# A graph and mixer layer on one core: residual sum in the edge stage, routing groups in another order, output gathers four blocks ahead

## The chip, the core and the metric

The kernel runs on one NeuronCore of a Trainium2 chip. The number that counts is the device time of one execution in microseconds (us). The engines are TensorE (PE, with its weight loads as PEld), VectorE (DVE), ScalarE (ACT), GpSimd (POOL) and SyncE (SP, which only issues DMAs here). Each engine works through its own queue in order, and the engines wait for each other by semaphores.

## What is computed

`x` is 6250 nodes by 256 features; there are 206,250 edges, sorted by destination. The layer is a graph attention, a linear attention mixer with a feed-forward part, and a mixture of six experts of which each node uses two:

```python
xn = _layernorm(x, axis=-1)
x = x + _L0_gnn_ref(xn, ...) + _L0_mix_ref(xn[None], ...)[0]
x = x + _L0_ffn_ref(_layernorm(x, axis=-1)[None], ...)[0]
# _L0_gnn_ref: returns h + elu(segment_sum(feat[src] * alpha, dst) + bias)
# _L0_mix_ref: ends in x = _layernorm(x + ff, ln2_g, ln2_b)
# _L0_ffn_ref: two experts of six for each row
expert_logits = jax.nn.softmax(rh @ router_w2 + router_b2, axis=-1)
top_w, top_i = jax.lax.top_k(expert_logits, TOP_K)
routing_weights = jax.nn.softmax(top_w, axis=-1)
h1 = relu(features @ expert_w1 + expert_b1); h2 = relu(h1 @ expert_w2 + expert_b2)
combined = jnp.sum(sel * routing_weights[..., None], axis=2)
```

So the rows that enter the router are `x + xn + elu(...) + mixer`. With elu(v) = max(v,0) + min(exp(v),1) - 1 this is the sum of `x + xn - 1`, the mixer's result and two elementwise terms.

## The kernel before

The nodes are 50 blocks of 125 rows (`NT`, `P`). The program is written by hand, one queue per engine, and four stages follow one another.

**Node stage**: layer norm, features, and tables. `xn` is stored in DRAM as `xn_d`.

**Edge stage**: 428 batches of four groups of 128 edges. For each batch POOL issues four indirect DMAs (`gather`, L659) that fetch source rows into the ring `G` of four batches. DVE, ACT and PE compute edge weights, multiply them in, and sum by destination into `acc`. Beside the second part of the batches runs the mixer: one node block in each pass of six batches, its steps spread over four passes. The last step is `result` (L1367), which puts the mixer's second layer norm into `ob`; SP stores it to `base_d` (`store_base`, L547).

**Routing stage**: ten groups (`AR`) of five blocks (`AU`). For one group g, in the order of the dependencies:

- `load_base` (SP, L568) loads `x`, `xn` and the mixer's rows into `mx`, `mq`, `mb`. `rows_in` (DVE, L1427) sums the three to `mt` in two operations (L1429, L1431) and divides the edge sums by their weights into `mg` (L1433, L1436).
- `elu_exp` (ACT, L928) takes the exponential `me`; `rows_sum` (DVE, L1439) adds everything into `acc` and takes mean and variance; `row_scales` (L1458) the reciprocal deviation; `norm_rows` (ACT, L942) the normed rows `fr`.
- PE transposes them (L1957), and computes the router's hidden layer (L1966) and its logits (L1974), with ACT in between (L950, L955).
- `logits_low` (DVE, L1465) and `top_two` (L1476) pick the two experts; `ranks` (PE, L1978) counts the rows of each expert that came before; `positions` (DVE, L1510) turns this into list positions.
- The lists themselves are one matrix product per block and choice (`add_to_lists`, PE, L1995) of two one-hot tiles: `hotb` from DVE (`one_hot_slots`, L1537, ten of 128 columns a group) and `hota` from POOL (`one_hot_places`, L689, ten of 300 columns a group). Each has one buffer, so tile n of a group waits until PE has read tile n of the group before.

On DVE the queue holds for each g: `rows_in(g+1)`, `logits_low(g)`, `rows_sum(g+1)`, `top_two(g)`, `row_scales(g+1)`, the routing weights, `positions(g)`, `one_hot_slots(g)`. PE's queue holds transposes, router, `ranks(g)`, then `add_to_lists(g-1)`. Ahead of the first group DVE also splits the experts' last bias into three bf16 parts on three partitions (`e3p`, `e3h`, `e3m`, `e3r`, seven operations on 1536 columns) and makes `x3l`, the low part of the experts' last weights (128 by 3072).

**Expert stage**: 54 tiles of 256 rows go through three layers. **Output stage**: for each of the 50 blocks POOL issues two indirect gathers from `y_d` (`gather_outputs`, L715, L719) into `zy`, DVE adds the two with their shares (L1684, L1686) into `oz`, and SP stores `oz`. `zy` and `oz` have two buffers, so block m waits for the sums of block m-2.

## Time and profile before

| | us |
|---|---|
| median of 3 runs | 3078.54 |
| lowest, highest | 3077.06, 3082.56 |
| profiled execution, its own time | 3084.2 |
| span of the profile | 3082.4 |
| PE, DVE, ACT, POOL busy | 2467.9, 2287.1, 1404.4, 2032.1 |

The busy times are averages over stages with different limits. The span starts with the first instruction and ends with the last; times in the rows below are microseconds from its start.

### The profile page before, as it was taken

Reading aid. Unit: us, or ns where it says so; the run is one execution under the profiler, and the core shown is the slowest. Engines: PE = TensorE matmul, PEld = TensorE weight load, DVE = VectorE, ACT = ScalarE, POOL = GpSimd, SP = SyncE. Lnnn points to the kernel's source line nnn. Section 1 sums busy time; section 2 is a strip of 40 time slices with the busy share of each in tenths; the row PEclk is TensorE's granted clock in tenths of the full one; section 3 lists DMA queues with packets and bytes.
Section 4 is the critical chain, followed back from the end, with each engine's and each line's share of the span. In section 5 each row is a group of like instructions: output and inputs, shape, how many; then the busy total and the mean of one; then the engine's idle time right before and its main releaser. Section 6 shows DMA issues by size and latency. Waiting matters only on the chain.

```text
span 3082.4 us, 69757 instructions
## 1 busy us (share of the span) xinstructions
PE 2467.9 (80%) x17568; PEld 1956.7 (63%) x17569; DVE 2287.1 (74%) x6805; ACT 1404.4 (46%) x4026; POOL 2032.1 (66%) x2050
## 2 busy tenths in 40 slices
PE   5688888888999999999999999999864555999800
PEld 4566666666777777777777777777643444999700
DVE  6577777777888888888888888888758775777532
ACT  3333333335455554545555454555423332888611
POOL 1377777777777777777777777777753776333265
PEclk8798888889999999999999999999965777999955
DMA  8644444434444444444444444444434341666444
GB/s 212 198 126 127 124 129 143 126 108 115 123 118 120 119 119 119 119 120 119 120 119 119 119 119 119 118 121 116 110 102 103 98 100 45 191 189 188 144 125 117
DMA packets 239539, 390.40 MB, mean 127 GB/s; under 512 B 48643, under 2 KB 177319, under 8 KB 239467
## 3 DMA queue, kind: packets, MB, share of 16 engines
q0 software_dynamic: 92832, 257.12, 30.8%
q1 hardware_dynamic: 133535, 119.52, 13.7%
q10 hardware_dynamic: 13100, 12.90, 1.6%
q8 instruction: 33, 0.54, 0.1%
q14 instruction: 39, 0.32, 0.0%
HBM read 336.71 MB, written 52.66 MB: 126 GB/s over the span
## 4 chain that ended last, share of the span: by engine, by line
PE 37%; POOL 18%; issue 17%; DVE 13%; DMA 10%; ACT 2%; DVEq 1%; ACTq 1%; POOLq 0%; SPq 0%
POOL G L659 17%; PE bank L1807 12%; DMA G<-feat_d,idx 6%; PE bank L2032 5%; PE bank L2049 3%; PE bank L1832 2%; DMA zy<-y_d,place 2%; PE bank L1995 2%; PE bank L1908 1%; PE bank L1764 1%; PE bank L1839 1%; PE bank L1777 1%; DVE acc L1205 1%; PE bank L1719 1%; PE bank L1901 1%
## 5 line engine op out<-in xcount | busy, mean ns | idle before, releaser
L659 POOL DMA_INDIRECT G<-feat_d,idx x1712 | 1628.2, 951 | 530.5 <-issue 477.6
L1807 PE MATMUL bank<-G,S 128*125 128x260 f32 x3424 | 943.1, 418 | 79.2 <-DVE acc L1205 61.7
L1807 PEld LDWEIGHTS bank<-G,S 128*125 128x125 f32 x3424 | 641.3, 201 | 236.6 <-DVE acc L1205 112.3
L784 ACT ACTIVATE ST<-bank 125x512 bf16<-125x512 bf16 x428 | 255.6, 597 | 938.2 <-PE bank L1764 930.8
L1232 DVE TENSOR_TENSOR G<-G,bank 128x1024 f32<-128x1024 f32 x428 | 520.0, 1215 | 67.7 <-ACT bank L796 40.3
L1205 DVE TENSOR_TENSOR acc<-bank,acc 125x260 f32 x858 | 365.7, 426 | 106.0 <-PE bank L1807 46.4
L1192 DVE TENSOR_SCALAR S<-iota,dstt 128x125 bf16<-128x125 f32 x1712 | 404.5, 312 | 2.4 <-issue 0.3
L1777 PEld LDWEIGHTS bank<-nodep,ST 125*128 125x128 bf16 x5136 | 217.6, 97 | 103.5 <-issue 35.1
L788 ACT ACTIVATE S<-S 128x500 f32<-128x500 bf16 x428 | 259.2, 606 | 0.3 <-issue 0.2
L689 POOL TENSOR_SCALAR hota<-col,over,toki 125x300 f32<-125x300 f32 x100 | 176.0, 1774 | 121.0 <-DVE over L1527 121.0
L1777 PE MATMUL bank<-nodep,ST 125*128 x5136 | 234.7, 168 | 7.3 <-issue 4.0
L701 POOL DMA_INDIRECT rt<-f_d,pidx x108 | 111.1, 1028 | 184.0 <-DVE pidx L1614 163.2
L1219 DVE TENSOR_TENSOR arg<-G,bank 128x16 f32<-128x16 f32 x428 | 72.0, 168 | 199.1 <-DMA G<-feat_d,idx 194.0
L1901 PE MATMUL bank<-yT,w 128*128 128x125 f32 x1600 | 203.7, 281 | 0.0
L1764 PEld LDWEIGHTS bank<-ident,S 128*125 128x125 bf16 x1712 | 156.7, 144 | 73.1 <-issue 65.0
L1908 PE MATMUL bank<-w,hT 128*125 128x256 f32 x800 | 197.5, 390 | 0.0
L1764 PE MATMUL bank<-ident,S 128*125 128x128 bf16 x1712 | 182.9, 232 | 11.5 <-DVE G L1232 6.6
L1901 PEld LDWEIGHTS bank<-yT,w 128*128 128x128 f32 x1600 | 187.2, 192 | 0.0
L719 POOL DMA_INDIRECT zy<-y_d,place x100 | 94.5, 945 | 88.9 <-DVE oz L1686 39.0
L1908 PEld LDWEIGHTS bank<-w,hT 128*125 128x125 f32 x800 | 141.9, 187 | 16.9
L796 ACT ACTIVATE bank<-arg 128x16 f32<-128x16 f32 x428 | 79.3, 185 | 149.5 <-DVE arg L1225 147.4
L1839 PE MATMUL bank<-vb,kb 125*128 125x129 f32 x200 | 43.4, 349 | 92.2 <-DVE kb L1286 92.2
(272 smaller groups left out, 3979.5 us busy)
## 6 DMA issues: line engine op xcount, KB each, us to landing
wr<-in_L_ffn_expert_w SPq DMA_DIRECT2D x108, 256.0 KB, 2.9
G<-feat_d,idx POOLq DMA_INDIRECT x1712
y_d<-yo SPq DMA_DIRECT2D x54, 256.0 KB
xm<-xT_d SPq DMA_DIRECT2D x100, 125.0 KB
xT_d<-xT ACTq DMA_DIRECT2D x10, 625.0 KB, 5.9
feat_d<-fe ACTq DMA_DIRECT2D x10, 568.8 KB
xin<-in_x SPq DMA_DIRECT2D x10, 560.0 KB
xn_d<-xn SPq DMA_DIRECT2D x10, 560.0 KB
```

Source lines behind the costliest of these rows:

```text
L659: pool.indirect_dma_start(G[:, j, :], None, feat_d, bass.IndirectOffsetOnAxis(ap=idx[:, j:j + 1], axis=0)).then_inc(s_g[bt], 16)
L689: pool.tensor_scalar(hota[:, n, :], col[0:P, :], over[:, v, 0, u, r:r + 1], toki[0:P, g * AU + u:g * AU + u + 1], ALU.is_equal, ALU.mult). ...
L784: act.activation(ST[0:P, par, :], turned[0:P, 0:BATCH * TE], ACT.Copy).then_inc(s_ste, 1)
L788: act.activation(S[:, ring, :, :], S16[:, ring, :, :], ACT.Copy).then_inc(s_Sf, 1)
L1192: last = dve.tensor_scalar(S16[:, ring, j, :], iota[:, :], columns[:, j:j + 1], None, ALU.is_equal)
L1205: dve.tensor_tensor(acc[:, ds(at_sum, ROW)], bank[2 + q][0:P, 0:ROW], acc[:, ds(at_sum, ROW)], ALU.add).then_inc(s_acc, 1)
L1232: dve.tensor_tensor(features, features, weights.unsqueeze(3).to_broadcast([128, BATCH, H, HD]), ALU.mult).then_inc(s_msg, 1)
L1764: last = pe.transpose(turned[0:P, j * TE:(j + 1) * TE], S16[:, ring, j, :], ident16[:, :])
L1777: last = pe.matmul(bank[1][:, j * 2 * H:(j + 1) * 2 * H], ST[0:P, par, j * TE:(j + 1) * TE], nodep[:, part, ds(at_node, 2 * H)], start=(pa ...
L1807: done = pe.matmul(bank[2 + q][0:P, 0:ROW], S[:, bt, j, :], G[:, bt * BATCH + j, :], start=(u == 0), stop=(u == PAIR - 1))
L1901: last = pe.matmul(bank[6 + half][:, c4 * P:(c4 + 1) * P], w1[:, c, f:f + 128], yT[:, c, :], start=(c == 0), stop=(c == 1))
L1908: last = pe.matmul(bank[6][0:P, 0:D], hT[:, f, :], w2[:, f, :], start=(f == 0), stop=False)
```

## The change

- `result` gets two more operations: `xa = x - 1 + xn` and `ob = ob + xa`. SP loads `x` and `xn` of a block into `xa` (`load_sums`, four DMAs for each block). `rows_in` loses L1429 and L1431, `load_base` loads only `mb`, in two buffers, and the wait for it moves to `rows_sum`.
- On DVE `rows_sum(g+1)` stands ahead of `logits_low(g)`, and `one_hot_slots` of a group comes one group later, ahead of `positions`. On ACT `elu_exp(g+1)` stands ahead of the copies of the transposes.
- For the last group six of the ten `hota` tiles are made by DVE, four by POOL.
- The bias is split on 96 partitions of 16 columns at the start of the mixer, and goes through DRAM to its three rows. `x3l` is computed by POOL.
- `zy` and `oz` have four buffers; block m waits for the sums of block m-4.

```diff
+            def load_sums(m):
+                past(sp, s_o, m)
+                for c, of in enumerate((x, xn_d)):
+                    rows_dma(sp, xa[:, c, :], of[ds(m * P, P), :], s_xs)
+
             load_xm(0)
             load_xr(0)
+            load_sums(0)
...
+                load_sums(i + 1)
             load_xr(NT - 1)
             for m in range(NT - 4, NT):
                 store_base(m)
+                if m + 1 < NT:
+                    load_sums(m + 1)
+            sp.wait_ge(q_split, 1)
+            sp.dma_start(e3_d.rearrange("r (p n) -> p r n", p=96), e3s[:, :, :]).then_inc(q_e3, 16)
+            sp.wait_ge(q_e3, 16)
+            sp.dma_start(e316[:, :], e3_d[:, :]).then_inc(q_e3, 16)
             sp.wait_ge(s_os, 32 * NT)
 
 
             def load_base(g):
-                past(sp, q_fr, g)
-                for to, of in ((mx, x), (mq, xn_d), (mb, base_d)):
-                    rows_dma(sp, to, blocks_of(of, g, P), q_ld)
+                past(sp, q_xf, g - 1)
+                rows_dma(sp, mb[:, g % 2, :, :], blocks_of(base_d, g, P), q_ld[g % 2])
...
+            load_base(1)
             for g in range(AR):
-                if g + 1 < AR:
+                if 0 < g and g + 1 < AR:
                     load_base(g + 1)
...
-            def store_out(m, v):
+            def store_out(m, c):
                 sp.wait_ge(p_o, TILES + m + 1)
-                rows_dma(sp, out[ds(m * P, P), :], oz[:, v, :], p_ys[v])
-
-            with sp.Fori(0, NT // 2) as i:
-                for v in range(2):
-                    store_out(i * 2 + v, v)
-            for v in range(2):
-                sp.wait_ge(p_ys[v], 16 * (TILES // 2) + 32 * (NT // 2))
+                rows_dma(sp, out[ds(m * P, P), :], oz[:, c, :], (p_ys + q_fo)[c])
+
+            for m in range(NT):
+                store_out(m, m % 4)
...
+            pool.wait_ge(q_x3h, 1)
+            pool.tensor_tensor(x3l[:, :, :, :], x3[:, :, :, :], x3h[:, :, :, :], ALU.subtract).then_inc(q_x3h, 1)
+
             def one_hot_places(g):
                 v = g % 2
                 pool.wait_ge(q_pos, 2 * g + 2)
-                for u in range(AU):
+                for u in range(AU if g + 1 < AR else 2):
...
-            def gather_outputs(m, v, free):
-                past(pool, p_o, free)
+            def gather_outputs(m, c):
+                past(pool, p_o, TILES + m - 3 if m >= 4 else 0)
                 settle(pool)
                 for r in range(2):
-                    pool.indirect_dma_start(zy[:, v, r, :], None, y_d,
+                    pool.indirect_dma_start(zy[:, c, r, :], None, y_d,
                                             bass.IndirectOffsetOnAxis(ap=place2[:, m, r:r + 1], axis=0)
-                                            ).then_inc(p_rt[v], 16)
+                                            ).then_inc(s_g[c], 16)
...
                 norm_rows(g)
+                if g + 1 < AR:
+                    elu_exp(g + 1)
                 rows_T(g)
                 router_hidden(g)
-                if g + 1 < AR:
-                    elu_exp(g + 1)
                 router_exps(g)
...
+            sch = Chain(dve, q_seen)
+            sch(dve.tensor_copy(e3s[:, 0, :], e3q[:, :]))
+            sch(dve.tensor_tensor(e3q[:, :], e3q[:, :], e3s[:, 0, :], ALU.subtract))
+            sch(dve.tensor_copy(e3s[:, 1, :], e3q[:, :]))
+            sch(dve.tensor_tensor(e3q[:, :], e3q[:, :], e3s[:, 1, :], ALU.subtract))
+            dve.tensor_copy(e3s[:, 2, :], e3q[:, :]).then_inc(q_split, 1)
...
+                dve.wait_ge(s_xs, 64 * (m + 1))
+                och.start(m * 3)
+                och.issue(dve.scalar_tensor_tensor(out=res[:, 1, :], in0=res[:, 1, :], scalar=zs[:, 18:19],
                                              in1=rows[0:P, G2, :], op0=ALU.subtract, op1=ALU.mult))
-                dve.scalar_tensor_tensor(out=ob[:, :], in0=res[:, 1, :], scalar=zs[:, 23:24],
-                                         in1=rows[0:P, E2, :], op0=ALU.mult, op1=ALU.add).then_inc(s_o, 1)
+                och(dve.scalar_tensor_tensor(out=xa[:, 0, :], in0=xa[:, 0, :], scalar=-1.0, in1=xa[:, 1, :],
+                                             op0=ALU.add, op1=ALU.add))
+                och(dve.scalar_tensor_tensor(out=ob[:, :], in0=res[:, 1, :], scalar=zs[:, 23:24],
+                                             in1=rows[0:P, E2, :], op0=ALU.mult, op1=ALU.add))
+                dve.tensor_tensor(ob[:, :], ob[:, :], xa[:, 0, :], ALU.add).then_inc(s_o, 1)
...
-                dve.wait_ge(q_ld, 96 * (g + 1))
-                mc(dve.scalar_tensor_tensor(out=mq[:, :, :], in0=mx[:, :, :], scalar=-1.0, in1=mq[:, :, :],
-                                            op0=ALU.add, op1=ALU.add))
-                dve.tensor_tensor(mt[:, :, :], mq[:, :, :], mb[:, :, :], ALU.add).then_inc(q_fr, 1)
...
+                dve.wait_ge(q_ld[v], 32 * (g // 2 + 1))
                 dve.wait_ge(q_dev, 2 * g + 1)
-                dve.wait_ge(q_fr, g + 1)
-                mc(dve.scalar_tensor_tensor(out=mt[:, :, :], in0=me[:, :, :], scalar=1.0, in1=mt[:, :, :],
+                mc(dve.scalar_tensor_tensor(out=mb[:, v, :, :], in0=me[:, :, :], scalar=1.0, in1=mb[:, v, :, :],
                                             op0=ALU.min, op1=ALU.add))
                 rows_so_far = acc[:, g * AU * ROW:(g + 1) * AU * ROW].rearrange("p (u n) -> p u n", n=ROW)
-                dve.scalar_tensor_tensor(out=rows_so_far[:, :, 0:D], in0=mg[:, :, :], scalar=0.0, in1=mt[:, :, :],
-                                         op0=ALU.max, op1=ALU.add).then_inc(q_xf, 1)
+                dve.scalar_tensor_tensor(out=rows_so_far[:, :, 0:D], in0=mg[:, :, :], scalar=0.0,
+                                         in1=mb[:, v, :, :], op0=ALU.max, op1=ALU.add).then_inc(q_xf, 1)
...
+                        if g + 1 == AR and u >= 2:
+                            dve.tensor_scalar(hota[:, n, :], col[0:P, :], over[:, v, 0, u, r:r + 1],
+                                              toki[0:P, g * AU + u:g * AU + u + 1], ALU.is_equal, ALU.mult
+                                              ).then_inc(q_slot, 1)
...
-            mc(dve.tensor_copy(e3h[:, :], e3p[:, :]))
-            mc(dve.tensor_tensor(e3r[:, :], e3p[:, :], e3h[:, :], ALU.subtract))
             row_scales(0)
-            mc(dve.tensor_copy(e3m[:, :], e3r[:, :]))
-            mc(dve.tensor_tensor(e3r[:, :], e3r[:, :], e3m[:, :], ALU.subtract))
-            mc(dve.tensor_scalar(e316[:, :], e3h[:, :], ident[0:3, 0:1], None, ALU.mult))
-            mc(dve.scalar_tensor_tensor(out=e316[:, :], in0=e3m[:, :], scalar=ident[0:3, 1:2], in1=e316[:, :],
-                                        op0=ALU.mult, op1=ALU.add))
-            dve.scalar_tensor_tensor(out=e316[:, :], in0=e3r[:, :], scalar=ident[0:3, 2:3], in1=e316[:, :],
-                                     op0=ALU.mult, op1=ALU.add).then_inc(q_e3, 1)
-            dve.wait_ge(q_x3h, 1)
-            dve.tensor_tensor(x3l[:, :, :, :], x3[:, :, :, :], x3h[:, :, :, :], ALU.subtract).then_inc(q_e3, 1)
             for g in range(AR):
                 if g + 1 < AR:
                     rows_in(g + 1)
+                    rows_sum(g + 1)
                 logits_low(g)
-                if g + 1 < AR:
-                    rows_sum(g + 1)
                 top_two(g)
                 if g + 1 < AR:
                     row_scales(g + 1)
                 routing_weights(g)
+                if g:
+                    one_hot_slots(g - 1)
                 positions(g)
-                one_hot_slots(g)
+            one_hot_slots(AR - 1)
...
+                dve.wait_ge(s_g[v], 16 * BATCH * ROUNDS + 32 * (m // 4 + 1))
+                dve.wait_ge((p_ys + q_fo)[v], (16 * (TILES // 2), 32 * (AR // 2))[v // 2] + 32 * (m // 4))
...
-                    pe.wait_ge(q_hot, at + 1)
-                    pe.wait_ge(q_slot, at + 1)
+                    late = n - 3 if g + 1 == AR and n >= 4 else 0
+                    pe.wait_ge(q_hot, min(at + 1, (AR - 1) * 2 * AU + 4))
+                    pe.wait_ge(q_slot, at + 1 + late)
```

DVE, one whole turn from the positions of a group to the next logits. In the rows below `mg` is the divided edge sum, `rk` and `over` belong to the positions, `bank,rb2r` are the logits. Before:

```order
L1523 COPY posa<-posf 125x10
L1526 CAST over<-overi 125x10
L1527 SCALAR_TENSOR_TENSOR over<-over,posf 125x10
L1537 TENSOR_SCALAR hotb<-col,over 125x128 x10
L1429 SCALAR_TENSOR_TENSOR mq<-mx,mq 125x1280
L1431 TENSOR_TENSOR mt<-mq,mb 125x1280
L1433 TENSOR_TENSOR mg<-acc 125x1280
L1436 TENSOR_TENSOR mg<-mg,rows 125x1280
L1469 TENSOR_TENSOR mw<-bank,rb2r 125x5x6
```

Now, the place where the positions begin, and then the place where they end:

```order
L1525 RECIPROCAL shares<-mw 125x5
L1526 TENSOR_TENSOR shares<-mw,shares 125x5
L1555 TENSOR_SCALAR hotb<-col,over 125x128 x10
L1531 TENSOR_TENSOR rk<-bank,cbase 125x30
L1533 TENSOR_REDUCE msum<-m 125x6
```

```order
L1544 CAST over<-overi 125x10
L1545 SCALAR_TENSOR_TENSOR over<-over,posf 125x10
L1451 TENSOR_TENSOR mg<-acc 125x1280
L1454 TENSOR_TENSOR mg<-mg,rows 125x1280
L1461 SCALAR_TENSOR_TENSOR mb<-me,mb 125x1280
L1464 SCALAR_TENSOR_TENSOR acc<-mg,mb 125x5x256
L1469 BN_STATS mw<-acc 125x6 x5
L1473 BN_AGGR mw<-mw 125x2 x5
L1487 TENSOR_TENSOR mw<-bank,rb2r 125x5x6
```

`hotb` moved ahead of the positions (and belongs to the group before), two of the wide sums are gone, and the other wide operations of the next group stand ahead of the logits.

DVE, the start of the routing stage, from the first row sums (`acc`) to the second group. Before:

```order
L1455 BN_AGGR mw<-mw 125x2 x5
L1552 CAST e3h<-e3p 3x1536
L1553 TENSOR_TENSOR e3r<-e3p,e3h 3x1536
L1461 RECIPROCAL mw<-mw 125x5
L1462 SCALAR_TENSOR_TENSOR mw<-mw 125x5
L1555 CAST e3m<-e3r 3x1536
L1556 TENSOR_TENSOR e3r<-e3r,e3m 3x1536
L1557 TENSOR_SCALAR e<-e3h,ident 3x1536
L1558 SCALAR_TENSOR_TENSOR e<-e3m,ident,e 3x1536
L1560 SCALAR_TENSOR_TENSOR e<-e3r,ident,e 3x1536
L1563 TENSOR_TENSOR x3l<-x,x3h 128x3072
L1429 SCALAR_TENSOR_TENSOR mq<-mx,mq 125x1280
```

Now:

```order
L1473 BN_AGGR mw<-mw 125x2 x5
L1479 RECIPROCAL mw<-mw 125x5
L1480 SCALAR_TENSOR_TENSOR mw<-mw 125x5
L1451 TENSOR_TENSOR mg<-acc 125x1280
L1454 TENSOR_TENSOR mg<-mg,rows 125x1280
```

The seven operations on the bias and the one on `x3l` left this place. In POOL's queue `x3l` now stands ahead of the first `hota`:

```order
L685 IOTA col 128x300
L687 AFFINE_SELECT tri<-ones 128x128
L692 TENSOR_TENSOR x3l<-x,x3h 128x3072
L701 TENSOR_SCALAR hota<-col,over,toki 125x300 x94
L713 DMA rt<-f_d,pidx 128x256 x8
```

## Rows read from the trace of the kernel before

**Rows 1.** Busy time by stretch: us, busy us and count by engine, PE clock, DMA.
```profile
core 0: us, PE busy (x) PEld busy (x) DVE busy (x) ACT busy (x) POOL busy (x), PEclk, DMA share, GB/s
...
800.00:2200.00 1400.00, 1301.57 (x10023) 1035.32 (x10022) 1148.12 (x3534) 721.28 (x2176) 1059.37 (x1118) 1.00 0.44 119
...
2298.00:2354.00 56.00, 11.68 (x54) 9.10 (x55) 42.18 (x91) 18.69 (x27) 0.85 (x5) 0.53 0.49 117
2354.00:2561.00 207.00, 112.50 (x524) 85.68 (x523) 160.57 (x537) 75.50 (x136) 148.53 (x81) 0.70 0.37 90
...
2597.00:2918.00 321.00, 303.31 (x2269) 274.46 (x2268) 223.09 (x436) 252.37 (x598) 111.26 (x109) 0.97 0.59 177
2918.00:3082.00 164.00, 0.00 (x0) 0.00 (x0) 48.52 (x100) 17.83 (x46) 94.33 (x100) 0.50 0.41 119
```

**Rows 2.** Waits, 800 to 2200: who waited for whom, us, times, longest.
```profile
POOL G L659 <- issue: 301.1, 988, 0.3
DVE arg L1219 <- DMA G<-feat_d,idx: 141.4, 173, 1.8
```

**Rows 3.** Timeline of DVE in the edge stage: start, us, operation.
```profile
1521.46 0.48 DVE L1372 SCALAR_TENSOR_TENSOR ob<-res,zs,rows 125x256 f32<-125x256 f32 x1
```

**Rows 4.** Timeline of DVE, start of the routing stage; idle before in brackets.
```profile
2299.75 0.17 DVE L1547 TENSOR_SCALAR cbase<-iota 128x6 f32<-128x6 f32 x1
...
2308.22 1.49 DVE L1429 SCALAR_TENSOR_TENSOR mq<-mx,mq 125x1280 f32<-125x1280 f32 x1 [8.30 <-DMA mb<-base_d]
...
2311.15 1.48 DVE L1433 TENSOR_TENSOR mg<-acc 125x1280 f32<-125x1280 f32 x1
...
2321.87 1.75 DVE L1553 TENSOR_TENSOR e3r<-e3p,e3h 3x1536 f32<-3x1536 f32 x1
2323.65 0.19 DVE L1461 RECIPROCAL mw<-mw 125x5 f32<-125x5 f32 x1
...
2330.93 3.34 DVE L1563 TENSOR_TENSOR x3l<-x,x3h 128x3072 fp32r<-128x3072 f32 x1
```

**Rows 5.** Timeline of PE: router of group 0, lists of group 7, transposes of group 9.
```profile
2336.09 1.25 PE L1974 MATMUL bank<-r,mrh 128*125 128x6 f32 x10 [1.03 <-ACT mrh L956]
...
2558.93 7.71 PE L1995 MATMUL bank<-hota,hotb 125*128 125x300 f32 x20
2566.47 1.23 PE L1957 MATMUL bank<-ident,fr 125*128 125x125 f32 x10
```

**Rows 6.** Timeline of DVE, routing groups 0 to 9.
```profile
2353.76 2.49 DVE L1537 TENSOR_SCALAR hotb<-col,over 125x128 f32<-125x128 f32 x10
...
2540.57 1.49 DVE L1429 SCALAR_TENSOR_TENSOR mq<-mx,mq 125x1280 f32<-125x1280 f32 x1
...
2559.11 0.19 DVE L1513 TENSOR_TENSOR rk<-bank,cbase 125x30 f32<-125x30 f32 x1 [1.58 <-PE bank L1987]
...
2573.89 0.19 DVE L1469 TENSOR_TENSOR mw<-bank,rb2r 125x30 f32<-125x30 f32 x1 [6.89 <-PE bank L1974]
```

**Rows 7.** Timeline of POOL: the one-hot tiles of groups 8 and 9.
```profile
2560.76 13.68 POOL L689 TENSOR_SCALAR hota<-col,over,toki 125x300 f32<-125x300 f32 x10 [6.73 <-DVE over L1527]
2581.78 13.98 POOL L689 TENSOR_SCALAR hota<-col,over,toki 125x300 f32<-125x300 f32 x10 [7.34 <-DVE over L1527]
```

**Rows 8.** Instructions by tile, hota and mt: count, ns min/median/max, first and last start.
```profile
L689 POOL TENSOR_SCALAR hota<-col,over,toki x100: 1362/1454/3140, 2353.9 to 2594.4; 125x300 f32<-125x300 f32 x100
...
L1431 DVE TENSOR_TENSOR mt<-mq,mb x10: 1491/1768/1769, 2309.7 to 2542.1; 125x1280 f32<-125x1280 f32 x10
```

**Rows 9.** Tile lists: its cast, and idle time of DVE before it, by releaser.
```profile
L1600 DVE CAST lists<-bank x1: 471/471/471, 2597.2 to 2597.2; 128x300 int32<-128x300 f32 x1
...
  PE bank L1995: 2.9, 1
```

**Rows 10.** Output stage: timeline of POOL, and waits from 2918 to 3082.
```profile
2932.81 0.95 POOL L719 DMA_INDIRECT zy<-y_d,place  x1 [0.30 <-issue]
...
POOL zy L719 <- DVE oz L1686: 39.0, 30, 1.7
```

More of the change, by code:

```diff
@@ L140, in gps_layer @@
     y_d = nc.dram_tensor("y_d", (TILES * TS, D), fp32, kind="Internal").ap()
+    e3_d = nc.dram_tensor("e3_d", (3, NE * D), bf16, kind="Internal").ap()
     base_d = nc.dram_tensor("base_d", (N, D), fp32, kind="Internal").ap()
@@ L144, in gps_layer @@
     dst2 = dst.rearrange("(t e) -> t e", e=PAIR * TE)
-    ctx, stage, edge, tables, early, mixer, experts, routing, split = [ExitStack() for _ in range(9)]
+    ctx, stage, edge, tables, early, mixer, experts, routing = [ExitStack() for _ in range(8)]
     with ctx:
@@ L161, in gps_layer @@
         r2 = sb("r2", [128, NE])
-        e3p = sb("e3p", [3, NE * D])
+        e3q = sb("e3q", [96, NE * D // 96])
+        e3s = sb("e3s", [96, 3, NE * D // 96], bf16)
         e316 = sb("e316", [3, NE * D], bf16)
@@ L259, in gps_layer @@
         bc = sb("bc", [128, 4, 2, 2], fp32, experts)
-        mx = sb("mx", [P, AU, D], fp32, routing)
-        mq = sb("mq", [P, AU, D], fp32, routing)
-        mb = sb("mb", [P, AU, D], fp32, routing)
-        mt = sb("mt", [P, AU, D], fp32, routing)
+        mb = sb("mb", [P, 2, AU, D], fp32, routing)
         mg = sb("mg", [P, AU, D], fp32, routing)
@@ L285, in gps_layer @@
         col = sb("col", [128, COLS], fp32, routing)
-        e3h = sb("e3h", [3, NE * D], bf16, split)
-        e3m = sb("e3m", [3, NE * D], bf16, split)
-        e3r = sb("e3r", [3, NE * D], fp32, split)
-        split.close()
         hota = sb("hota", [P, 2 * AU, COLS], fp32, routing)
@@ L404, in gps_layer @@
         q_x3h = sem("q_x3h")
-        q_ld = sem("q_ld")
+        q_ld = [sem(f"q_ld{i}") for i in range(2)]
         q_pos = sem("q_pos")
@@ L606, in _ @@
                 store_tile(tile_at(1, 0, t))
-            def store_out(m, v):
+            def store_out(m, c):
                 sp.wait_ge(p_o, TILES + m + 1)
-                rows_dma(sp, out[ds(m * P, P), :], oz[:, v, :], p_ys[v])
-            with sp.Fori(0, NT // 2) as i:
-                for v in range(2):
-                    store_out(i * 2 + v, v)
-            for v in range(2):
-                sp.wait_ge(p_ys[v], 16 * (TILES // 2) + 32 * (NT // 2))
+                rows_dma(sp, out[ds(m * P, P), :], oz[:, c, :], (p_ys + q_fo)[c])
+            for m in range(NT):
+                store_out(m, m % 4)
+            for c in range(4):
+                sp.wait_ge((p_ys + q_fo)[c], (16 * (TILES // 2), 32 * (AR // 2))[c // 2] + 32 * len(range(c, NT, 4)))
         @block.gpsimd
@@ L2058, in expert_tile @@
                 last_layer(tile_at(step, k, c - 2))
-            pe.wait_ge(q_e3, 2)
+            pe.wait_ge(q_e3, 32)
+            pe.wait_ge(q_x3h, 2)
             pe.wait_ge(q_tab, 1)
```

27 lines of the change are left out of this document (12 added, 15 removed).

## The prediction

> **What bounds the kernel now.** I read the busy time by stretch first, since the stages have different limits [rows 1]. Then I read for each stage which wait ends last.
>
> In the edge stage POOL is the clock. Its waits are 0.3 us each and at most 0.3 us, 988 of them [rows 2]: that is the pause which follows every indirect DMA, not a wait for somebody. One DMA takes 0.95 + 0.30 = 1.25 us, as the row of the output stage shows too [rows 10], and 1118 of them by 1.25 fill 1398 of the 1400 us [rows 1]. DVE is busy 1148 us there and waits 141.4 us for gathers that have not landed [rows 1, 2]. So DVE, PE and ACT have slack, and a batch costs four issues.
>
> In the routing stage groups 0 to 8 are spread over 207 us [rows 1]: from the first one-hot tiles of group 0 at 2353.76 to those of group 8 at 2560.76 [rows 6, 7], 25.9 us a group. Busy in them are DVE 160.6, POOL 148.5 and PE 112.5 us [rows 1], which is 20.1, 18.6 and 14.1 us a group. No engine is full. What repeats is a ring: DVE's logits and top two, ranks on PE, positions on DVE, lists on PE, transposes and router on PE and ACT, and then the next logits. DVE's wide row operations stand inside this ring. The last turn is the one that shows the ring without them, since after group 8 there is no next group to prepare: POOL starts at 2560.76 and at 2581.78 [rows 7], 21.0 us apart. In it DVE waited 6.89 us for PE before the logits [rows 6].
>
> The expert stage (321 us, PE busy 303) is bound by PE. In the output stage POOL is busy only 94 of 164 us [rows 1] and waits 39.0 us for DVE's sums, 30 times [rows 10].
>
> **Residual sum in the edge stage.** `result` gets two operations of 125 by 256. The neighbour of that shape and kind takes 0.48 us [rows 3], so 50 blocks by 0.96 is 48 us of DVE. The floor is zero. I take zero: a block comes once in a pass of six batches, 6 by 4 by 1.25 = 30 us, and in 30 us DVE waits 141.4 / 1400 by 30 = 3.0 us for gathers [rows 1, 2]. 0.96 fits into that. If the cover were gone it would cost 48 us at most. SP gets four more DMAs in 30 us. They stand behind the store of the block before, a whole pass ahead of their reader, and nothing urgent is queued behind them. The traffic is moved, not new. The split of the bias in 16 columns is five short operations, once, beside batches with the same slack: zero.
>
> **Start of the routing stage.** Before, DVE is ready at 2299.92, waits 8.30 us for the three loads, and starts `mg` at 2311.15 after the two sums [rows 4]. Now `mg` needs no load: 11.2 us earlier. From `mg` to the reciprocals it took 12.5 us (2311.15 to 2323.65) [rows 4], of which some 2.3 were two operations of the bias split (one is the 1.75 us of L1553) that stood ahead of them, longer than ACT's square root took. From the reciprocals PE had the logits of group 0 at 2336.09 + 1.25 = 2337.34 [rows 5], 13.7 us, and from logits to positions, with nothing of the next group between, takes 2581.78 - 2573.89 = 7.9 us [rows 6, 7]. Sum: 2299.9 + 10.2 + 13.7 + 7.9 + 0.3 for DVE's wait = 2332.0, against 2353.76: 21.8 us. The row operations of group 1, now ahead of the logits, fit into the 13.7 us of ACT and PE: DVE needs at most 10.2 us for them, its wait for ACT's exponential with them.
>
> **`x3l` on POOL.** This takes some of it back. POOL has 32 us until its first tile, so its own time is covered unless it is longer. The question is what its reads do to DVE. Rows show both directions: `hota` takes at least 1.36 and at most 3.14 us [rows 8]; the difference is 1.78, one whole `mt` (median 1.77). And `mt` takes 1.77 against 1.49 at the least [rows 8], that is 0.28 us lost to a POOL operation that reads 300 columns. `x3l` reads twice 3072. If the hold grows with what is read it is 0.28 by 20.5 = 5.7 us, and `mg` L1436 stands behind it. The ends: 0.3 us, if the two take turns; 1.4 / 300 by 3072 = 14 us, if DVE waits for all of the instruction, with 1.4 us for one `hota` (13.98 us for ten) [rows 7]. I take 5.7, nearest to what `mt` shows.
>
> The Trainium skill (SBUF — State Buffer, Who interferes with whom) says that a DVE instruction with two SBUF inputs and a GpSimd one that reads SBUF share a read interface, and the second to issue blocks until the first ends. By that rule the trace agrees on POOL's side (1.78 us longer), while on DVE's side the 0.28 us is less than a whole `hota`; the rule at its word would make the start 14 - 5.7 = 8.3 us later than my sum. The skill's GPSIMD Engine Reference (Performance versus the Vector engine) has 4497 ns for a `tensor_tensor` of 2048 columns; an estimate from it is 6.7 us for `x3l`, and the sum would then be 1 us worse. No row here shows such an instruction.
>
> **The turns of the routing stage.** The last turn is the model: 21.0 us, without DVE's row operations inside. Can the others come down to it? DVE: 20.1 less 1.49 + 1.77 for the two sums [rows 6, 8] is 16.8 us of work, plus about 1.3 us in which it waits for ACT's exponential: under 21. The wait of 1.58 us for the ranks [rows 6] is now filled by `hotb` (2.49 us for ten, without waits [rows 6]), which costs 0.9 us ahead of the positions, but PE's ring does not pass through the positions: its lists need tiles that are a turn old. POOL: 18.6, and less, since it loses time only against wide DVE operations and two of six are gone. PE's part alone is lists to transposes 7.5 us (2558.93 to 2566.47), transposes to logits 7.4 (2566.47 to 2573.89) [rows 5, 6], and 6.1 for top two and ranks. So PE's ring is late next, at 21.0. ACT's exponential now stands ahead of the copies of the transposes; it is ready when DVE's two `mg` are done, about 1 us before PE's transposes, so it costs nothing. Eight turns: 207.0 - 8 by 21.0 = 39.0 us. Last turn: 0.9 us lost by `hotb`.
>
> Bounds of a turn: 19.9 us, if PE keeps the high clock through the lists (0.70 of full speed was granted here [rows 1]) and the exponential becomes the wait; 23 us, if POOL's tiles and PE's lists lose as much to closer packing as they win.
>
> **Tail.** From POOL's last start to `lists` it took 2597.2 - 2581.78 = 15.4 us, of which DVE waited 2.9 for PE [rows 7, 9], and PE for POOL's ten tiles of 1.4 us. Four tiles are 5.6 us, and DVE's six, 0.25 us by 300 / 128 = 0.6 us each from `hotb` [rows 6], are 3.5 us on its own way. The wait goes, and the 3.5 take its place in part: 1.5 us won, between 0 and 3.
>
> **Output gathers.** 100 issues by 1.25 = 125 us. Now they take the 164 us less 8 after the last issue: 156. With four buffers a block may start when the sums of four blocks before are done, four by 2.5 = 10 us back, while issue, landing and sums take about 6 us. 31 us won. The lower end is 16, if landing slows when more gathers are open; the other end is 31, since POOL can't issue faster. DVE (48.5 us) and ACT (17.8) are far from full [rows 1].
>
> **Sum.** 21.8 - 5.7 + 39.0 - 0.9 + 1.5 + 31 = 86.7 us. The profiled execution took 3084.2 us (span 3082.4 and 1.8 around it), so its like would take 2997.5. The median is 5.7 us lower than the profiled one, so the forecast is 3078.5 - 86.7 = 2991.8, say 2992 us.
>
> **Rivals.**
> - *The ring runs faster.* POOL's subtraction and DVE take turns (+5.4), and a turn is 19.9 (+8.8): 2978 us. For it: PE idles less between lists and router, so its clock may stay up. Against: in the last turn, already without DVE's part, it was still 21.0. 22%.
> - *The routing stage gives some back.* The whole `x3l` blocks DVE (-8.3), as the page's rule has it, or turns of 23 us (-16): 3000 to 3016 us. For it: POOL's 3.14 us tile. 18%.
> - *Output gathers wait for landings* at 2.8 us a block instead of 2.5: 3007 us. For it: nothing but that four were never open here; against: the edge stage issues at 1.25 with more open. 4%.
> - *DVE's cover in the edge stage is too thin.* Some batches wait one after the other, and 10 to 48 us come on top: 3002 to 3040 us. Against: POOL's ring of four batches absorbs several us, and the sums of a batch come long before POOL asks for them. 8%.
> - *Slower than before.* The loads of `xa` stand in the edge stage's DMA queues, which move 119 GB/s there, and a gather or POOL's issue of it gets longer. It decides at 86.7 / 50 = 1.7 us a block, or 0.07 us for each of some 1200 gathers: beyond it, for example 3090 us. Against: four loads of 125 rows beside 24 gathers. 3%.
>
> My forecast holds 45%. Its own range is 2984 to 3000. The range of 8 in 10 takes the first rival and most of the second and third: 2973 to 3014. What can be told from no change here is about 0.2%, 6 us; the cases give faster 0.96, same 0.01, slower 0.03.
>
> **What would show it.** POOL's gathers in the edge stage still 1.25 us apart, and routing beginning near 2298. The first `hota` near 2338 and its starts 21 us apart; DVE's second `mg` blocked for some 6 us beside `x3l`. POOL's output gathers without waits, 125 us. Wrong would be: gathers that start late in the edge stage, turns that stay above 23 us, or a DVE that waits for `x3l` till 2315.

## The result, and the profile after

The changed kernel takes 3055.2 us (median of 4 runs, 3054.7 to 3063.2), the kernel before 3078.0 beside it: ratio 0.9929, 95% interval 0.9910 to 0.9948. It is faster by 0.7%, clear of the noise, which is 22.8 us where 86.7 were forecast, and above the range. The profiled execution took 3063.2 us (span 3061.4, 21.0 less than before).

The start of each stage, read from the timelines, shows where the 21 us come from (cbase is DVE's first small operation once the edge stage is done):

| from ... to | before | after | won | forecast |
|---|---|---|---|---|
| span's start to cbase | 2299.8 | 2369.2 | -69.4 | 0 |
| cbase to first hota of group 0 | 54.2 | 39.5 | 14.7 | 21.8 - 5.7 |
| eight turns, to group 8 | 206.8 | 166.6 | 40.2 | 39.0 |
| last turn | 21.0 | 20.4 | 0.7 | -0.9 |
| last hota start to lists | 15.4 | 12.0 | 3.4 | 1.5 |
| lists to first output gather | 320.6 | 320.2 | 0.4 | 0 |
| first to last output gather | 155.5 | 124.0 | 31.5 | 31 |
| to the end of the span | 9.1 | 9.6 | -0.5 | 0 |

Everything behind the edge stage won 90.4 us; the edge stage lost 69.4. Busy time by stretch of the changed kernel, columns as in [rows 1]:

```profile
core 0: us, PE busy (x) PEld busy (x) DVE busy (x) ACT busy (x) POOL busy (x), PEclk, DMA share, GB/s
800.00:2200.00 1400.00, 1254.27 (x9532) 1014.45 (x9532) 1096.99 (x3444) 687.96 (x2073) 1017.97 (x1061) 0.96 0.45 122
2367.00:2409.00 42.00, 12.86 (x55) 10.27 (x56) 30.84 (x79) 18.84 (x27) 8.42 (x6) 0.51 0.25 65
2409.00:2575.00 166.00, 110.31 (x523) 83.86 (x522) 127.80 (x520) 75.75 (x136) 128.08 (x80) 0.77 0.20 58
2608.00:2928.00 320.00, 303.40 (x2268) 274.80 (x2268) 223.08 (x436) 252.53 (x598) 110.00 (x109) 0.98 0.57 177
2928.00:3061.00 133.00, 0.00 (x0) 0.00 (x0) 48.53 (x100) 17.82 (x46) 94.58 (x100) 0.50 0.50 147
```

POOL issued 1061 gathers in the 1400 us of the edge stage, 57 fewer than in [rows 1], and DVE is less busy although it has more to do. Work does not explain that. Its waits, 800 to 2200, against [rows 2]:

```profile
DVE acc L1217 <- issue: 128.7, 207, 4.5
...
DVE G L1244 <- ACT bank L808: 94.8, 66, 1.9
...
POOL G L668 <- PE bank L1818: 81.6, 93, 4.5
...
DVE arg L1231 <- DMA G<-feat_d,idx: 1.7, 2, 1.1
```

DVE's 141.4 us of waiting for gathers are down to 1.7. In their place stand 128.7 us, up to 4.5 at a time, in which DVE waited for nothing that the profile shows ("issue"; 23.8 us before). Waits for ACT have come too: 94.8 us at L1244, 5.9 before. POOL now waits for PE, up to 4.5 us (0.3 before). Where the longest sit is seen in the timeline of DVE (start, us, operation, idle before in brackets):

```profile
1530.51 0.42 DVE L1401 TENSOR_TENSOR res<-bank,y 125x256 f32<-125x256 f32 x1
1534.56 0.43 DVE L1217 TENSOR_TENSOR acc<-bank,acc 125x260 f32 x1 [3.63 <-issue]
```

L1401 is the last operation of `two_passes`: the stall lies where DVE's loop jumps back. And POOL's timeline, five microseconds on:

```profile
1536.49 0.96 POOL L668 DMA_INDIRECT G<-feat_d,idx  x1 [0.30 <-issue]
1539.55 0.95 POOL L668 DMA_INDIRECT G<-feat_d,idx  x1 [2.10 <-PE bank L1818]
```

The list of DMA queues on the page names what comes in at such places: the queue that fetches instructions (queue: packets, MB, share). After, and before:

```profile
span 3061.4 us, 70113 instructions
...
q14 instruction: 149, 1.22, 0.1%
```

```profile
span 3082.4 us, 69757 instructions
...
q14 instruction: 39, 0.32, 0.0%
```

110 more fetches of 8 KB, and 111 of the 149 lie between 800 and 2200 us. The same row for 1000 to 1060 us of the changed kernel, one turn of the loop, has five; the kernel before has none there:

```profile
q14 instruction: 5, 0.04, 0.2%
```

### The profile page after: what moved, and what is told of

It reads as the page before. It is cut to its first block, busy times and chain, and to the rows that moved or that the text cites. A ratio compares the mean times of both kernels' runs of the same rounds, so it can differ in the third digit from the quotient of the medians.

```text
span 3061.4 us, 70113 instructions
## 1 busy us (share of the span) xinstructions
PE 2476.2 (81%) x17568; PEld 1982.5 (65%) x17569; DVE 2252.9 (74%) x6888; ACT 1406.1 (46%) x4026; POOL 2024.3 (66%) x2045
## 4 chain that ended last, share of the span: by engine, by line
PE 36%; DVE 24%; issue 20%; POOL 6%; ACT 5%; DVEq 4%; DMA 3%; ACTq 1%; POOLq 0%; SPq 0%
PE bank L1818 10%; PE bank L2044 5%; DVE G L1244 5%; POOL G L668 5%; PE bank L2061 3%; DVE S L1204 3%; PE bank L1912 2%; DVE acc L1217 2%; PE bank L1843 2%; PE bank L2007 2%; ACT L808 2%; DVEq L1217 2%; POOL zy L731 2%; DMA G<-feat_d,idx 2%; PE bank L1775 1%
## 5 line engine op out<-in xcount | busy, mean ns | idle before, releaser
L1818 PE MATMUL bank<-G,S 128*125 128x260 f32 x3424 | 955.7, 425 | 137.7 <-DVE acc L1217 131.2
L1818 PEld LDWEIGHTS bank<-G,S 128*125 128x125 f32 x3424 | 666.8, 206 | 277.4 <-DVE acc L1217 157.0
L1244 DVE TENSOR_TENSOR G<-G,bank 128x1024 f32<-128x1024 f32 x428 | 520.0, 1215 | 146.5 <-ACT bank L808 127.3
L1204 DVE TENSOR_SCALAR S<-iota,dstt 128x125 bf16<-128x125 f32 x1712 | 392.8, 306 | 3.6 <-issue 1.6
L1788 PE MATMUL bank<-nodep,ST 125*128 x5136 | 227.7, 168 | 12.2 <-issue 11.0
L701 POOL TENSOR_SCALAR hota<-col,over,toki 125x300 f32<-125x300 f32 x94 | 147.8, 1587 | 76.3 <-DVE over L1545 76.3
L1775 PE MATMUL bank<-ident,S 128*125 128x128 bf16 x1712 | 183.7, 232 | 11.7 <-DVE G L1244 6.4
L731 POOL DMA_INDIRECT zy<-y_d,place x100 | 94.8, 948 | 57.2 <-issue 29.9
```

Source lines behind the costliest of these rows:

```text
L731: pool.indirect_dma_start(zy[:, c, r, :], None, y_d, bass.IndirectOffsetOnAxis(ap=place2[:, m, r:r + 1], axis=0)).then_inc(s_g[c], 16)
L1204: last = dve.tensor_scalar(S16[:, ring, j, :], iota[:, :], columns[:, j:j + 1], None, ALU.is_equal)
L1244: dve.tensor_tensor(features, features, weights.unsqueeze(3).to_broadcast([128, BATCH, H, HD]), ALU.mult).then_inc(s_msg, 1)
L1775: last = pe.transpose(turned[0:P, j * TE:(j + 1) * TE], S16[:, ring, j, :], ident16[:, :])
L1788: last = pe.matmul(bank[1][:, j * 2 * H:(j + 1) * 2 * H], ST[0:P, par, j * TE:(j + 1) * TE], nodep[:, part, ds(at_node, 2 * H)], start=(pa ...
L1818: done = pe.matmul(bank[2 + q][0:P, 0:ROW], S[:, bt, j, :], G[:, bt * BATCH + j, :], start=(u == 0), stop=(u == PAIR - 1))
```

## Experiments: the edge stage

My theory (T1): the body of DVE's loop over pairs of passes grew from 330 instructions to 340 and was shifted by 7 more ahead of it (the bias split), so that it no longer fits where instructions are kept, and is fetched again each time the loop jumps back, 22 times by five. The rivals: the added work has used up DVE's cover (T2), or the added transfers slow the gathers (T3).

**Shift the loop.** The place of code can be changed without its content: memsets of one element, where DVE waits for its first gathers.

```
+            for n in range(88):
+                dve.memset(spare[0:1, n:n + 1], 0.0)
             dve.wait_ge(s_gload, 48)
```

> The changed kernel with 88 one-element memsets on DVE ahead of its mixer loop, where DVE waits for the first gathers anyway; nothing else differs. Theory T1 (the loop body of DVE has come to lie across one more block of instruction memory, so DVE's instructions are fetched again in every turn of the loop): the fetches between 800 and 2200 us go, the turn goes back from 62.6 to about 60 us, and the time from 3055 to 2985-2990 us. Theory T2 (the added work and the wait for the loads of xa have used up DVE's cover of the gathers): the body does the same work, so 3055 us stay. Theory T3 (the added loads slow the gathers by their traffic): 3055 us too.

Measured: 2999.2 us, ratio 0.9737 (0.9715 to 0.9758). 88 instructions more make the changed kernel 56 us faster (59 by the two ratios). The instruction queue is back to its old count, and DVE waits for gathers again (page, then waits):

```profile
span 2995.1 us, 70201 instructions
...
q14 instruction: 39, 0.32, 0.0%
```

```profile
DVE arg L1234 <- DMA G<-feat_d,idx: 114.6, 119, 2.6
...
DVE acc L1220 <- issue: 27.5, 156, 0.2
...
DVE G L1247 <- ACT bank L809: 11.7, 34, 1.3
```

The reverse, in the kernel before:

> The kernel before, with 12 one-element memsets on DVE ahead of the same loop; nothing else differs, so no residual sum and no loads of xa in the edge stage. T1: the loop of before comes to lie across one more block too, is fetched again in every turn, and the time rises from 3078 to about 3140 us. T2 and T3: 12 memsets in a wait of DVE cost under 1 us, 3078 to 3079 us.

Measured: ratio 1.0036 (1.0025 to 1.0048), 11 us slower, with 149 packets in the instruction queue and "issue" at 129.7 us. The mechanism of T1 is there, its price is not: the same fetches cost 11 us here and 56 there. So the work has a part in it.

> The changed kernel with the residual sum done on 8 of the 260 columns only, and with only 8 columns of x and xn loaded into xa: the same number and order of instructions and transfers, nearly none of their work and bytes. The sum is left out of the computation for the other 252 columns. T1: no change, 3052 to 3055 us. T2 (the 0.96 us of added work per block) and T3 (the 2 x 130 KB of added traffic per block): the loss of about 69 us in the edge stage goes, 2985 to 2990 us.

Measured: 3018.4 us, ratio 0.9803 (0.9777 to 0.9828), 37 us less than the changed kernel, still 149 packets. No theory alone gives that. The start of cbase, which marks the edge stage's end, puts the runs side by side. Runs with the same edge stage scatter: 2293.4 to 2299.8 without the sum (five profiles, mean 2296.0), 2298.3 to 2306.1 with it (eight, mean 2301.7), both without fetches.

| edge stage ends at | kept | fetched again |
|---|---|---|
| without the sum | 2296.0 | 2312.5 (12 memsets) |
| sum on 8 columns | 2301.3 | 2325.2 |
| whole sum | 2301.7 | 2369.2 |

The sum alone costs 5.7 us. The fetches alone cost 16.5 with 12 memsets, but that price depends on the place of the body, as further runs below show. The clean comparison is between the last two rows, which have the same instructions at the same places: the full width of the sum and of its loads costs 0.4 us when the body is kept and 44.0 when it is fetched again.

DVE's waits for gathers show the cover. Without the sum they are 141.4 us in the 23.3 turns of 60 us, 6.1 us a turn; with it 114.6, 4.9 a turn. The stalls take 128.7 - 27.5 = 101 us, 4.5 a turn. With 12 memsets in the kernel before, 800 to 2200:

```profile
POOL G L660 <- PE bank L1810: 27.9, 73, 1.9
...
DVE arg L1222 <- DMA G<-feat_d,idx: 7.2, 10, 1.8
```

The fetches have used up the cover in both kernels: 7.2 us of waits for gathers are left there, 1.7 in the changed kernel. What differs is what reaches POOL, which sets the pace of this stage. It waits for PE up to 1.9 us there and up to 4.5 here, and in the 1400 us it issues 1105 and 1061 gathers, 13 and 57 fewer than before. At 1.25 us each that is 16 and 71 us, which is the loss. The gathers themselves do not come late to DVE, so T3 is not what costs here.

> As the run with 88 memsets, but with the residual sum on 8 of 260 columns and 8 columns loaded into xa (the sum is left out of the computation for the rest). Routing began at 2306.1 with 88 memsets and at 2299.8 before. If DVE's added work (0.84 us a block) or the bytes make these 6.4 us: 2299 to 2301, and 2993 us. If it is the number of transfers and packets, which stays, or the scatter between runs: still 2303 to 2307, and 2996 to 3000 us.

Measured: cbase at 2301.3, ratio 0.9718 (0.9695 to 0.9741). Between the two expectations, and inside the scatter of the whole sum: what makes the 5.7 us, width or number, stays open.

**A stall without a fetch.** If the lump matters and not the fetch, DVE's own work at the same place must do the same:

```
             with dve.Fori(2, NT // 2) as triple:
+                for n in range(2):
+                    dve.tensor_reduce(spare[0:1, n:n + 1], w2[0:1, :, :], mybir.AxisListType.XY, ALU.add)
                 two_passes(triple)
```

> As the run with 88 memsets, so without the instruction fetches, but with two sums over 2048 columns of one partition at the head of DVE's loop body, some 2.2 us each, 4.4 us at the place where the fetches stood. They stand for the stall alone. T-cover (the stall is paid where it outlasts DVE's cover, whatever makes it): the edge stage loses most of what the fetches cost, routing begins at 2345 to 2370 and the time is some 3040 to 3060 us. T-fetch (the fetch costs by something of its own, as its traffic or a flushed queue): DVE waits 4.9 us a turn for gathers and takes up 4.4 of work; at most 15 us.

Measured: 3057.4 us, ratio 0.9933 (0.9916 to 0.9949), cbase at 2362.7, with 39 instruction packets. Its timeline of DVE at the loop's head:

```profile
1526.18 4.46 DVE L1440 TENSOR_REDUCE spare<-w 1x1 f32<-1x2048 f32 x2
1530.57 0.41 DVE L1220 TENSOR_TENSOR acc<-bank,acc 125x260 f32 x1
```

Its waits, 800 to 2200:

```profile
DVE G L1247 <- ACT bank L809: 76.3, 56, 2.0
...
POOL G L669 <- PE bank L1823: 75.6, 86, 3.4
```

4.5 us of plain work a turn cost 61 us of the edge stage, nearly as much as the fetches (67.5); the difference is within the 7.8 us by which runs with the same edge stage scatter. So no price of the fetch beyond its stall is seen. It is also shown that 4.9 us of average wait a turn do not take up 4.5 us of work: DVE's waits for gathers are gone altogether, but 76.3 us of waiting for ACT stand in their place (11.7 without the lump), and POOL issues 1064 gathers instead of 1113. Whether it matters that the 4.5 us come in one piece is not shown, since no run spreads them over the turn.

**Where the edge lies.** Five more places of the unchanged loop of 330 instructions, in the kernel before:

> The kernel before with 88 memsets at the place where 12 cost 11 us and brought the instruction fetches into every turn. T1 as alignment (what decides is where the loop body of DVE begins in a block of 128 instructions, 8 KB, so that 12 more move it over an edge and 88 more move it past the next beginning): the packets of the instruction queue are back to 39 and the time is that of before, 3078 to 3080 us. Rival (any instructions ahead of the loop cost, the more the worse; or the size of the program does): at least the 11 us of the 12, and up to 80 us.

> The kernel before with 3 memsets. By my count of DVE's instructions the loop body of before begins 51 behind a multiple of 128 and has 330, and it is kept if it lies in three blocks of 128: 51 + 3 + 330 = 384 still does. 39 packets in the instruction queue, 3078 to 3082 us. If the count or the rule is off: 149 packets, 3090 us.

> The kernel before with 6 memsets: 51 + 6 + 330 = 387, beyond three blocks of 128. 149 packets in the instruction queue, 3087 to 3093 us. If the edge lies between 6 and 12: 39 packets, 3080 us.

> The kernel before with 72 memsets. Kept with 0, 3, 6 and 88, fetched again with 12: if what counts is that the 330 instructions of the body lie in three blocks of 128, the edge lies behind 6 to 11 more, and the body is kept again only from 80 to 86 more on, when it begins in the next block. 72 is then fetched again: 149 packets in the instruction queue, 3087 to 3093 us. Rival (a finer grid than 128, or the 12 a special case): 39 packets, 3075 to 3082 us.

> The kernel before with 150 memsets. Kept with 0, 3, 6 and 88 memsets, fetched again with 12 and 72. Two rules fit all of these: the body of 330 must lie in three blocks of 128 instructions, with its beginning at 42 to 47 of a block; or in two blocks of 256, with its beginning at 170 to 175. With 150 more the beginning is at 64 to 69 by either count: beyond 54 of a block of 128, so fetched again (149 packets, 3087 to 3125 us); but well below 182 of a block of 256, so kept (39 packets, 3075 to 3085 us). The second is the rule of the Trainium skill (Runtime: NRT & Kernel Launch, Instruction fetch mechanics), which has a window of two pages of 256 instructions.

| memsets | 0 | 3 | 6 | 12 | 72 | 88 | 150 |
|---|---|---|---|---|---|---|---|
| instruction packets | 39 | 39 | 39 | 149 | 149 | 39 | 150 |
| cbase at, us | 2299.8 | 2294.1 | 2293.4 | 2312.5 | 2336.9 | 2297.8 | 2305.7 |

My starting count of 51 was wrong (6 memsets should have been fetched). The rule fits all seven places: the body is kept when its 330 instructions lie in three blocks of 128, with its beginning now placed at 43 to 48 of a block. Two blocks of 256 fit the places from 0 to 88 as well; 150, which was fetched, excludes them. What a fetched body costs differs with its place: read from cbase, against the mean of 2296.0, 10, 16 and 41 us in a kernel without the sum, each from one profile. By time, 88 memsets give 1.0013 (1.0003 to 1.0023), 150 give 1.0007 (0.9996 to 1.0018), so 2 us rather than 10, and 72 gave 3121.5 us in one run, 41 us over before and well above the 3087 to 3093 that I expected.

## Experiments: the other terms

All start from the run with 88 memsets (2999 us), so that the edge stage is out of the way. From cbase to the first `hota` it took 37.9 us, and a turn 20.7.

**Order against sum.** Each engine's old order of the routing groups, with the sum still in the edge stage:

```
                 if g + 1 < AR:
                     rows_in(g + 1)
-                    rows_sum(g + 1)
                 logits_low(g)
+                if g + 1 < AR:
+                    rows_sum(g + 1)
...
-                if g:
-                    one_hot_slots(g - 1)
                 positions(g)
+                one_hot_slots(g)
```

> As the run with 88 memsets, but each engine has its old order in the routing stage: DVE has logits, then rows_sum of the next group, then positions, then hotb; ACT has the exponential behind the router's first layer. The residual sum stays in the edge stage. Forecast's theory (the order is what brings a turn from 25.9 to 21 us, and the sum alone would have given DVE's 3.3 us only): turns of 22.6 to 24, 15 to 28 us slower than with the new order. Rival (the sum alone did it, the order is worth nothing): turns stay 20.8, within 3 us.

Measured: ratio 0.9876 (0.9857 to 0.9895), 43 us slower. Groups 0 to 8 start at 2350.09 to 2556.22, 25.8 us a turn, against 25.9 in the kernel before: both theories missed. Taking two wide operations away from DVE won nothing at all as long as the order stood. The waits say where their time went. DVE's wait for the logits, 2360 to 2530, in the kernel before and in this run:

```profile
DVE mw L1469 <- PE bank L1974: 5.4, 7, 1.9
```

```profile
DVE mw L1490 <- PE bank L1987: 22.4, 6, 3.8
```

The sums stood ahead of the logits, and without them DVE waits there 3.7 us a time instead of 0.8. In the ring stand the wide operations of `rows_sum`, which the old order has between the logits and the top two. PE's wait for what DVE makes of the top two (`m`), in this run, and then in the new order with 88 memsets (2344 to 2560, and 2344 to 2460):

```profile
PE bank L1997 <- DVE m L1521: 84.0, 9, 9.7
```

```profile
PE bank L1998 <- DVE m L1521: 20.0, 5, 4.1
```

That is 9.3 us a turn, as in the kernel before (74.4 us in eight), against 4.0. The other way round:

> The changed kernel with 88 memsets ahead of the mixer loop (2999 us, 0.9737 of the time before), and the residual sum back in the routing stage: two operations of 1280 columns a group before mg, x and xn loaded with base. T-hidden (the two operations fit into a turn whose ring is PE's): turns stay at 20.8 us, the edge stage wins 6 us, the start loses the load wait and two sums (11 us): 5 us slower than with the sum moved. T-ring (they stand in the ring): 3.3 us a turn more as well, some 30 us slower.

Measured: ratio 0.9820 (0.9800 to 0.9841), 26 us slower, between the two. Turns of 23.5 us (2340.49 to 2528.71). So in the new order the sum is worth 2.9 us a turn, and the order is worth 5.1 with the sum gone and 2.3 with it there.

**`x3l`.** The blocked operation stands in the timeline of the changed kernel, DVE first, then POOL:

```profile
2369.36 1.49 DVE L1451 TENSOR_TENSOR mg<-acc 125x1280 f32<-125x1280 f32 x1
2370.89 7.82 DVE L1454 TENSOR_TENSOR mg<-mg,rows 125x1280 f32<-125x1280 f32 x1
```

```profile
2370.18 7.19 POOL L692 TENSOR_TENSOR x3l<-x,x3h 128x3072 fp32r<-128x3072 f32 x1 [1.99 <-ACT x3h L982]
```

`mg` is 6.33 us longer than its 1.49. It ends 1.3 us behind `x3l`: DVE waited until all of POOL's instruction was done. Three other places for it:

> As the run with 88 memsets, but POOL's subtraction x3l (one instruction of 3072 columns, 7.19 us) is made in 12 of 256. Theory whole-instruction (a two-input operation of DVE waits for the end of POOL's instruction): mg waits for at most one or two pieces of 0.6 us, so its 7.8 us become 2 to 3, and routing wins some 5 us. Theory shared (DVE is slowed as long as POOL reads): mg keeps losing some 6 us, no change.

> As the run with 88 memsets, but x3l is done by DVE, as before, now behind the reciprocals of group 0 and ahead of group 1's mg. It cost DVE 3.34 us before. If it is covered by ACT's and PE's 13.7 us to the first logits: 6 us faster than with 88 memsets (no block of mg). If DVE is the one that is waited for: 3 us faster.

> As the run with 88 memsets, but x3l on DVE in one piece, behind rows_sum of group 1 and ahead of the logits of group 0, where DVE waits 3.6 us for PE. If the wait hides its 3.35 us and mg is no longer blocked: 6 us faster than with 88 memsets (from DVE ready to first hota 31.5 us instead of 37.9), and the fastest version so far, 0.970 of the time before. Rival: ACT and PE come earlier once mg is, the wait is then shorter, and it gives 3 us only, as the other two places of x3l did.

Measured, ratio to before and time from cbase to the first `hota`: 12 pieces 0.9709 (0.9686 to 0.9732), 34.5 us; DVE ahead of `mg` 0.9722 (0.9694 to 0.9750), 34.6 us; DVE behind rows_sum 0.9721 (0.9700 to 0.9742), 32.8 us. The pieces, in the timeline of that run:

```profile
2302.12 1.89 DVE L1459 TENSOR_TENSOR mg<-mg,rows 125x1280 f32<-125x1280 f32 x1
```

0.40 us lost to pieces of 0.73 instead of 6.33 to one of 7.19, but at each two-input operation as long as pieces last. The late place hides nearly all of it (5.1 of 6.3 us): DVE starts the logits right behind it, without the wait of 3.6 us:

```profile
2323.80 3.33 DVE L1581 TENSOR_TENSOR x3l<-x,x3h 128x3072 fp32r<-128x3072 f32 x1
2327.04 0.19 DVE L1487 TENSOR_TENSOR mw<-bank,rb2r 125x30 f32<-125x30 f32 x1
```

The three medians, 2989 to 2992 us, can't be told apart; they are the best versions of this study.

> As the run with 88 memsets, but x3l in 12 pieces of 256 columns on POOL, two behind the one-hot tiles of each of the first six groups, where POOL waits 4.5 us anyway. A candidate to beat both kernels. If the whole block of DVE's mg goes and the pieces fall where DVE is not waited for: 6 us faster than with 88 memsets, some 2992 us, and 3 us faster than the 12 pieces in a row at the start. If DVE loses 0.4 us at each two-input operation beside a piece and those stand in the ring: no faster than the 12 pieces in a row.

Measured: ratio 0.9735 (0.9714 to 0.9757), nothing won. The start took 33.3 us, 4.6 less, but the nine turns 190.4 instead of 185.7. POOL's timeline shows the first of them:

```profile
2331.57 15.96 POOL L699 TENSOR_SCALAR hota<-col,over,toki 125x300 f32<-125x300 f32 x10 [34.24 <-DVE over L1550]
2347.49 1.41 POOL L708 TENSOR_TENSOR x3l<-x,x3h 128x256 fp32r<-128x256 f32 x2
2353.60 16.04 POOL L699 TENSOR_SCALAR hota<-col,over,toki 125x300 f32<-125x300 f32 x10 [4.71 <-DVE over L1550]
```

A turn is 22.0 us, and POOL's wait for DVE is as long as ever (4.7). Where the time went stands in DVE's timeline, here and in the run with 88 memsets alone:

```profile
2347.41 1.62 DVE L1519 TENSOR_TENSOR mo<-iota,mw 125x30 f32<-125x30 f32 x2
```

```profile
2359.77 0.29 DVE L1517 TENSOR_TENSOR mo<-iota,mw 125x30 f32<-125x30 f32 x2
```

`mo` belongs to the top two, with two inputs, and it ends 0.1 us behind the two pieces: 1.3 us later than without them. PE waits for no `hota` in these turns, but 1.3 us longer for `m`. This is the second case of the expectation: the pieces have fallen where DVE is waited for. Whether POOL's own time would lengthen the ring is not shown by this run.

**Output and tail.**

> As the run with 88 memsets, but the output gathers run 2 blocks ahead instead of 4 (one number in POOL's wait). Forecast's theory (the number of blocks ahead is what hides landing and sums): POOL waits for DVE's sums again and the stage takes about 31 us more, 3029 us. Rival (the unrolled loop or the single queue of semaphores did part of it): less than 20 us more, under 3020 us.

Measured: ratio 0.9819 (0.9800 to 0.9838), 25 us slower. The gathers take 153.1 us instead of 123.8: 29.3 us by that one number. Waits of POOL with two ahead, 2850 to 3010:

```profile
POOL zy L732 <- DVE oz L1700: 35.6, 27, 2.4
```

In the changed kernel, 2928 to 3061, they are gone:

```profile
POOL zy L731 <- issue: 29.9, 98, 0.3
...
POOL zy L731 <- DVE oz L1697: 0.3, 1, 0.3
```

> As the run with 88 memsets, but POOL makes all ten one-hot tiles of the last group, as before; DVE makes none of them. From POOL's last start to the cast of the lists it took 15.4 us before and 11.9 with six tiles on DVE. If the split alone made that: 15.4 us again, 3.5 us slower than with 88 memsets, about 3002 us. If the new order has a share in it: 13 to 14 us, under 2 us slower.

Measured: ratio 0.9740 (0.9718 to 0.9762), no difference in time. From the last `hota` start to the lists it took 14.5 us against 11.9: the split is worth 2.6 us, and the order 0.9.

## Why the prediction missed

- **Wrong: "Residual sum in the edge stage ... I take zero."** This step failed, by 69 us. Its bound failed too: "if the cover were gone it would cost 48 us at most" counted only the added work. The sum alone costs 5.7 us. What cost the rest is that ten more instructions in a loop, and seven ahead of it, moved the body over the edge of what DVE keeps of its code. Of the 69 us, 44 come only where these fetches and the full width of the sum and its loads meet. The step weighed DMAs and microseconds, and not instructions.
- **The rival "DVE's cover in the edge stage is too thin"** named the place and the cover, but put the cause in the batches' own waits and ended at 3040. Its argument against, that POOL's ring absorbs several us, does not hold for 4.5 us more a turn: the lump shows it. I had compared an average wait (3.0 us in 30) with an average of added work. That held for the sum, but not for the stall, where waits for ACT took the place of the waits for gathers.
- **The rival "Slower than before" by the loads** did not come. The edge stage moved 127 GB/s with them and without fetches, and was 5.7 us longer.
- **Start of the routing stage: 16.1 forecast, 14.7 measured.** `x3l` took 6.33 us against 5.7, but the reason I gave (a hold that grows with what is read) was the wrong one. DVE waited for the end of the whole instruction; the price was lower than my 14 us for that case since the instruction took 7.19 us, 2.3 ns a column, where I had 1.4 us for 300. This is the rule of the Trainium skill (SBUF — State Buffer, Who interferes with whom), which I had weighed and set aside: by it the trace agrees, in the single piece and in the twelve.
- **Turns: 39.0 forecast, 40.2 measured**, 20.8 us each against 21.0. Right in size, and the model of the last turn held. But the working took DVE's two sums and the order as one; the runs show that the sums alone were worth nothing in the old order. What the order won is the time of `rows_sum` between the logits and the ranks. The clock stayed somewhat higher, 0.77 against 0.70 of full speed granted.
- **Last turn and tail: 0.6 forecast, 4.1 measured**, mis-sized. `hotb` did not cost its 0.9, and the split was worth 2.6.
- **Output: 31 forecast, 31.5 measured**, and the number of blocks ahead is shown to be the cause.
- Without the fetches the changed kernel takes 0.9737 of the time before, which at 3078 us is 2997: 5 us over the forecast, inside its own range of 2984 to 3000. That does not mend the forecast, which was for the kernel as it stands.

## What to carry to other kernels

Before adding to a loop that lives on one engine's cover, count that engine's instructions, and in the profile look at the instruction queue's packets inside the loop's time: if they repeat with the turn, the body is fetched again, and some padding ahead of the loop may be worth more than the edit. Do not set a stall against an average wait: see whether the engine that sets the pace still issues as often. And where a ring of engines sets the pace, see first which work stands between its waits: taking away work ahead of a wait may only make the wait longer, and putting work in another order may win more.

## What the runs showed of the hardware, unexpected

- DVE keeps a loop body of 330 instructions over 23 turns (39 packets on the instruction queue in the whole run), or fetches it again with five packets of 8 KB a turn (149), by its place alone; blocks of 128 instructions fit all seven places. The Trainium skill (Runtime: NRT & Kernel Launch, Instruction fetch mechanics) says that a taken branch to a target outside a window of two pages, 256 instructions each, has to wait for a fetch. On the stall the trace agrees; on the window it differs, since two such pages would keep the body at 150 memsets, where it was fetched (12 and 72 fit both), and the measurement decides.
- Such a turn costs DVE some 4.5 us, most of it in one piece at the jump (3.63 us in the row above, 4.5 at the longest), and the kernel between 2 us (150 memsets, by time) and 68, by the place of the body and by what else DVE has to do.
- A DVE operation of 30 columns with two inputs takes 1.6 us instead of 0.3 (two of them together) beside two POOL subtractions of 256 columns.
- A subtraction of 3072 columns takes 7.19 us on POOL and 3.34 on DVE, and in twelve pieces POOL's takes 13.8 us beside DVE's work.
